# A graph network kernel: the place one-hots of layer 1 take their column numbers from PSUM

### What is the reference?

```python
def gcn_conv(x, edge_index, edge_weight, W, b, num_nodes):        # layers 0 and 1 of the kernel
    row, col = edge_index[0], edge_index[1]
    deg = segment_sum(edge_weight, col)
    dis = where(deg > 0, rsqrt(deg), 0.0)
    norm = dis[row] * edge_weight * dis[col]
    xl = x @ W
    return segment_sum(xl[row] * norm[:, None], col) + b

def gated(x, edge_index, W1, b1, W2, b2, gamma, beta):             # layer 2 of the kernel
    src, tgt = edge_index
    h = relu(concatenate([x[src], x[tgt]], 1) @ W1 + b1)
    w = sigmoid(h @ W2 + b2)[:, 0]
    attended = x + segment_sum(w[:, None] * x[src], tgt)
    return layernorm(attended) * gamma + beta

h = relu(layernorm(x))
x = x + relu(gcn_conv(relu(gcn_conv(h, ...W1, b1)), ...W2, b2)) + h
h = relu(layernorm(x))
x = x + gated(h, ...)
```

### What does the change do?

Ahead of layer 1's work TensorE multiplies `ident` by `iota` once, into the first 128 columns of bank 6, and the place one-hots of layer 1 compare with these instead of with `iota` in SBUF. VectorE waits for this matmul once before it begins the layer's work. Layer 0 and all other one-hots keep reading `iota` from SBUF.

```diff
--- before.py
+++ after.py
@@ -362,6 +362,7 @@
 
         s_lines = [sem(f"s_lines{j}") for j in range(BUFS)]
         s_one = sem("s_one")
+        s_iota = sem("s_iota")
         s_weighed = sem("s_weighed")
         s_hotP = sem("s_hotP")
         s_got = sem("s_got")
@@ -1089,6 +1090,7 @@
                         pe.wait_ge(s_scaled, GROUPS)
                     else:
                         pe.wait_ge(s_rows, WINDOWS)
+                        pe.matmul(bank[6][:, 0:P], ident[:, :], iota[:, :], start=True, stop=True).then_inc(s_iota, 1)
                     binned = [(8, turned), (2, ranks_of((2,), True)), (4, sorts(0)), (6, sorts(1))] * (layer == 0)
                     sweep(pe, PARTS * PAIRS, [(lag, got)] + binned + [(0, tiles), (lag + 1, scattered)]
                           + [(0, ranks_of((0, 1), False))] * (layer == 0), PARTS)
@@ -1736,8 +1738,9 @@
                 def hots_of(i, c):
                     wait(dve, s_scat, windows_until(i, c - BUFS) + layer * PAIRS * WINDOWS)
                     size = PART_SIZES[c]
+                    numbers = iota if layer == 0 else bank[6][:, 0:P]
                     dve.tensor_tensor(hotP(c % BUFS)[:, 0:size * P].rearrange("p (w f) -> p w f", f=P),
-                                      iota[:, :].unsqueeze(1).to_broadcast([P, size, P]),
+                                      numbers[:, :].unsqueeze(1).to_broadcast([P, size, P]),
                                       localS[:, ds(i * WINDOWS + PART_FIRST[c], size)].unsqueeze(2).to_broadcast(
                                           [P, size, P]), ALU.is_equal).then_inc(s_hotP, 1)
 
@@ -1920,6 +1923,8 @@
                 elif lane is main and layer < 2:
                     if layer == 0:
                         dve.wait_ge(s_streamed, 1)
+                    else:
+                        dve.wait_ge(s_iota, 1)
                     binned = [(7, keep), (0, members), (1, ranked_first), (3, ranked_last), (5, second)] * (layer == 0)
                     sweep(dve, PARTS * PAIRS, [(lag + 3, folded), (lag, ones_of), (lag + 1, hots_of), (2, bases_of),
                                                (2, adds), (0, builds)] + binned, PARTS)
```

### What did one profiled run look like?

How to read it: one execution, slowest core, us unless ns; L and a number is a source line. 1 busy time by engine, 2 the same in 40 slices (tenths; PEclk the granted TensorE clock), 3 DMA queues, 4 the chain that set the end, 5 groups by cost and what they waited for, 6 DMA issues and landing times.

```text
span 2372.3 us, 62360 instructions
## 1 busy us (share of the span) xinstructions
PE 1968.3 (83%) x16750; PEld 1714.0 (72%) x16750; DVE 1608.7 (68%) x4840; ACT 987.2 (42%) x3370; POOL 1484.8 (63%) x1420
## 2 busy tenths in 40 slices
PE   3445899999899978999899887589998899889895
PEld 2223788788788868888788776477777778777775
DVE  5996776776777665565555557567676677667676
ACT  0302444445454443333333326344444444444444
POOL 0407767677677407777777740767677777777770
PEclk9685999999999989999999988799999999999998
DMA  3011322222232233333333323656666666666651
GB/s 93 0 51 48 84 76 76 80 76 76 74 81 76 65 88 93 99 92 95 93 89 97 90 57 117 168 161 167 163 167 173 167 169 165 161 165 167 172 153 58
DMA packets 233601, 257.57 MB, mean 109 GB/s; under 512 B 65120, under 2 KB 200552, under 8 KB 233448
## 3 DMA queue, kind: packets, MB, share of 16 engines
q0 software_dynamic: 53312, 128.54, 20.6%
q1 hardware_dynamic: 180136, 127.44, 19.8%
HBM read 235.29 MB, written 19.84 MB: 108 GB/s over the span
## 4 chain that ended last, share of the span: by engine, by line
PE 39%; issue 16%; POOL 15%; DMA 13%; DVE 10%; DVEq 4%; SPq 1%; ACT 1%; POOLq 0%; ACTq 0%
POOL msg L767 14%; DMA msg<-rows,picked 12%; PE bank L961 6%; PE bank L972 6%; PE bank L1063 4%; PE bank L1036 4%; PE bank L1041 3%; PE bank L952 3%; PE bank L1007 3%; PE bank L1026 3%; PE bank L1066 2%; PE bank L1080 2%; DVEq L1690 2%; DVE raw L1775 2%; PE bank L991 1%
## 5 line engine op out<-in xcount | busy, mean ns | idle before, releaser
L767 POOL DMA_INDIRECT msg<-rows,picked x1372 | 1436.3, 1047 | 604.9 <-issue 375.4
L1198 ACT ACTIVATE kept<-bank,weightS 128x128 f32<-128x128 f32 x1372 | 382.1, 373 | 646.5 <-PE bank L961 595.8
L961 PE MATMUL bank<-tables 128*128 128x128 f32 x2744 | 382.3, 292 | 17.2 <-issue 9.3
L961 PEld LDWEIGHTS bank<-tables 128*128 128x128 f32 x2744 | 342.9, 201 | 52.1 <-issue 18.4
L972 PE MATMUL bank<-tables,kept 64*128 64x128 f32 x5488 | 366.7, 281 | 14.1 <-DVE S L1753 12.7
L972 PEld LDWEIGHTS bank<-tables,kept 64*128 64x128 f32 x5488 | 324.3, 188 | 42.8 <-ACT kept L1198 18.9
L952 PE MATMUL bank<-hot,msg 128*128 128x128 f32 x1568 | 257.8, 294 | 86.5 <-DMA msg<-rows,picked 44.6
L952 PEld LDWEIGHTS bank<-hot,msg 128*128 128x128 f32 x1568 | 212.5, 198 | 126.2 <-issue 87.5
L1739 DVE TENSOR_TENSOR tables<-iota,localS 128x768 f32<-128x768 f32 x224 | 217.5, 971 | 57.3 <-PE bank L972 56.9
L1036 PE MATMUL bank<-msg,ident 128*128 128x512 f32 (+1 forms) x336 | 164.5, 572 | 99.2 <-DMA msg<-rows,picked 98.9
L1733 DVE TENSOR_SCALAR tables<-lines,partIndex 128x768 f32<-128x768 bf16 x224 | 143.6, 641 | 148.0 <-DMA lines<-lists 122.4
(11 more groups left out here) (276 smaller groups left out, 2821.3 us busy)
## 6 DMA issues: line engine op xcount, KB each, us to landing
lines<-lists SPq DMA_DIRECT2D x245, 192.0 KB
msg<-rows,picked POOLq DMA_INDIRECT x1372
bwin<-brows SPq DMA_DIRECT2D x224, 64.0 KB
rows<-tables SPq DMA_DIRECT2D x28, 448.0 KB, 3.1
kept<-places SPq DMA_DIRECT2D x84, 128.0 KB
wT<-lists SPq DMA_DIRECT2D x49, 192.0 KB
kept<-places SPq DMA_DIRECT2D x84, 96.0 KB
lines<-lists SPq DMA_DIRECT2D x35, 224.0 KB
```

The lines of the kernel that those rows point to most:

```text
L767: pool.indirect_dma_start(out=msg[:, slot, 0:width], out_offset=None, in_=table[:, :], in_offset=bass.IndirectOffsetOnAxis(ap=picked[:, n, ...
L961: pe.matmul(got_bank(n, k), oneT(c % BUFS)[:, at:at + P], T[:, w, :], start=True, stop=True).then_inc(s_got, 1)
L1198: act.activation(kept[:, w % KEPT, :], got_bank(n, k), ACT.Copy, scale=weightS[:, ds(i * WINDOWS + w, 1)]).then_inc(s_evac, 1)
```

### How fast was the old version?

| | before |
|---|---|
| median of 3 runs | 2381.64 us (2371.83 to 2390.2) |
| profiled execution, its own time / its span | 2374.11 / 2372.3 us |
| granted TensorE clock, mean of the span | 0.93 |
| TensorE matmul / weight load busy | 1968.3 us (83%) / 1714.0 us (72%) |
| VectorE busy | 1608.7 us (68%) |
| ScalarE busy | 987.2 us (42%) |
| GpSimd busy | 1484.8 us (63%) |
| gathers (L767), all layers | 1372, 1436.3 us, mean 1047 ns |
| place one-hot (L1739), layers 0 and 1 | 224, 217.5 us, mean 971 ns |
| list one-hot (L1733), layers 0 and 1 | 224, 143.6 us, mean 641 ns |

### What did the forecast say?

Layer 1 was taken to go at the pace of GpSimd's gathers: 2381.6 us, less 12 us for holds lifted from them, plus 1 us for the filling and later start, gave 2371 us, range 2358 to 2385.

### Did it help?

The edit saved 0.97% of the run time.

| | before | after |
|---|---|---|
| median | 2379.09 us (2371.83 to 2390.2, 4 runs) | 2357.65 us (2351.24 to 2360.19, 4 runs) |
| ratio, 95% interval | | 0.9903 (0.9876 to 0.9931) |
| profiled execution, its own time / span | 2374.11 / 2372.3 us | 2358.86 / 2357.1 us |
| granted TensorE clock, mean of the span | 0.93 | 0.925 |
| first gather of layer 1 begins | 883.6 us | 881.9 us |

The kernel is 21.4 us faster, and the gathers of layer 1, which reach to about 1400 us of the span before, take 21.3 us less. That the two agree so closely is chance, since one is a difference of medians and the other of two single executions. Ahead of the gathers little moved: layer 1 begins 1.7 us earlier.

A forecast was written before the change was run, and what follows sets the result against it.

The forecast's parts named there:

- GpSimd sets the pace of the layer: Layer 1: 76 gathers of 1.01 us, 0.30 us ahead of each, fill 99.6 us, the whole stretch.
- The hold, and that PSUM lifts it: Layer 1 gathers wait for place one-hots with both inputs in SBUF; one input in PSUM removes about 16 us of excess.
- a quarter of the gain is given back to them, to the builds and to TensorE: Layer 1: earlier gathers meet list one-hots or builds more often, TensorE stops some; a quarter off 16 us leaves 12 us.
- Something given back to TensorE: Layer 1: TensorE, with 9% left, stops some of the earlier gathers; part of the quarter taken off.
- The 3.7 us that the prediction read as waiting for TensorE: Layer 1: in 300 us GpSimd waited 3.7 us for TensorE.
- A PSUM input costs VectorE 0.05 us more: Layer 1's 112 place one-hots each 0.05 us longer: 6 us on an engine 57% busy.
- The strongest way to the other side: Layer 1: hold not tied to input's place; 112 place one-hots 0.3 us longer, 34 us, a third on the path: 2393 us.
- 1 for the filling: Start of layer 1: the filling matmul and VectorE's later start cost under 1 us.
- the 1% that was given the best chance: Whole kernel: a time within 1% of the kernel before, chance 0.84.

The follow-up runs named there:

- the last run: Kernel before, with layer 1's list one-hots comparing the list in SBUF with partition numbers in PSUM, place one-hots unchanged: 2369.88 us, ratio 0.9988 (0.9970 to 1.0006).
- second profile: Profile of the changed kernel run again, nothing further changed, beside three other kernels on one chip: 2355.12 us, ratio 0.9912 (0.9882 to 0.9943) against the kernel before.

### Why the cause was right and the gain was sized too small

The main cause: before the change, a gather that GpSimd began while VectorE was in a place one-hot (L1739, the one that the change touches) stood still until that one-hot ended, because both of its inputs lay in SBUF; 58 of layer 1's 392 gathers waited so. Layer 1 goes at the pace of the gathers, so all of that was time of the kernel. With one input in PSUM the hold is gone: the time that layer 1's gathers take above 0.943 us each fell from 28.1 to 6.5 us, from first to last they took 496.1 us instead of 517.4, and the kernel 2357.65 us instead of 2379.09, a ratio of 0.9903 (0.9876 to 0.9931). With the bank filled and waited for but the numbers read from SBUF the ratio was 1.0001 (0.9981 to 1.0020), and on that chip the layer's gathers took 519.2 us against 500.1 in the changed kernel.

**GpSimd sets the pace of the layer: right.** The prediction read that from 76 gathers of 1.01 us and 0.30 us ahead of each in 100 us. After, 79 gathers of 0.965 us fill the same stretch. With the place one-hot cut from 966 to 284 ns, on top of the change, VectorE had 76 us less to do and the layer's gathers took 500.3 us against 500.1 in the changed kernel on the same chip: VectorE's time isn't what is waited for.

**The hold, and that PSUM lifts it: right.** The excess under the place one-hot fell from 16.1 to 0.3 us. A place one-hot with both inputs in SBUF but of 128 columns instead of 768 gave the gain as well, 0.9877 (0.9848 to 0.9906), so what costs is how long VectorE holds GpSimd off. VectorE has less work there too, but with the numbers in PSUM the short one-hot gave 0.9897 and the whole one 0.9912 on the same chip. One timeline row of the kernel before is enough to see it: the gather that began at 1008.76 us took 1.26 us, so it ended at 1010.02; 0.81 us before, at 1009.21, lies the end of the one-hot (1008.25 + 0.95 = 1009.20). Undisturbed it takes 0.94 us, and with one of the place one-hot's inputs in PSUM the 92 gathers that fell into it lost 0.3 us between them. That it is SBUF which the gather is held off, as the prediction read it, is the author's reading: the runs show when gathers are held, and that one-hots with an input in PSUM held none to speak of (0.3 us for the 92 gathers under place one-hots, nothing under the list one-hots of the last run), not what is shared.

**The list one-hots (L1733, which the change leaves alone) keep their holds, and a quarter of the gain is given back to them, to the builds and to TensorE: wrong, and this is the step that sized it too small.** The prediction took 27 us of excess (28.1 by the full timelines), gave 60% of it to the place one-hot (16 us; 16.1 of 28.1 measured, 57%), and took a quarter off because earlier gathers would meet list one-hots and builds more often or be stopped by TensorE: 12 us. The share was well read. The builds did take more, 3.3 us instead of 1.6 (4.1 in a second profile). But the list one-hots' part did not grow; it fell with the other, from 8.0 to 1.8 us (4.0 in the second profile). Most of it was one chain with the place one-hot's. A gather let go at the end of a place one-hot ends 0.81 us later, and the next begins 0.30 us after that, 1.11 us behind the one-hot; VectorE, with its add and its builds done, is by then often a quarter of a microsecond into its next list one-hot, and the gather stands for 0.24 us again. In the kernel before, 26 of the 41 gathers that met a list one-hot came right behind one that a place one-hot had held, and they lost 5.6 of the 8.0 us. These rows of it show the repeat:

```profile
1080.99 0.95 DVE L1739 TENSOR_TENSOR tables<-iota,localS 128x768 f32<-128x768 f32 x1
1081.64 1.11 POOL L767 DMA_INDIRECT msg<-rows,picked  x1 [0.31 <-issue]
...
1082.83 0.61 DVE L1733 TENSOR_SCALAR tables<-lines,partIndex 128x768 f32<-128x768 bf16 x1
1083.06 1.20 POOL L767 DMA_INDIRECT msg<-rows,picked  x1 [0.30 <-issue]
1084.19 0.96 DVE L1739 TENSOR_TENSOR tables<-iota,localS 128x768 f32<-128x768 f32 x1 [0.75 <-PE bank L972]
1084.56 1.40 POOL L767 DMA_INDIRECT msg<-rows,picked  x1 [0.30 <-issue]
...
1091.26 1.23 POOL L767 DMA_INDIRECT msg<-rows,picked  x1 [0.30 <-issue]
1092.79 1.19 POOL L767 DMA_INDIRECT msg<-rows,picked  x1 [0.30 <-issue]
1094.29 1.20 POOL L767 DMA_INDIRECT msg<-rows,picked  x1 [0.30 <-issue]
```

A gather of about 1.2 us, held by a list one-hot, lies between two that a place one-hot held. The excess that went is 28.1 - 6.5 = 21.6 us (17.5 in the second profile), not 12. The other way round it holds too: with the list one-hots freed of their hold and the place one-hots left as they were, the list's part went to zero and the place one-hot's rose from 16.1 to 26.7 us, 27.1 in all, and the ratio was 0.9988 (0.9970 to 1.0006); the list one-hots are 0.31 us longer in that kernel, and how much of the rise is due to that isn't told apart. So the two lines' excesses were not two costs that can be taken off one by one. How much of the list's part stays is not settled by the chain alone: other gathers meet list one-hots instead, and with the place one-hot cut to one window, its numbers in PSUM, they lost 5.8 us there. A run that shifts only the distance between the gathers and the list one-hots wasn't made.

**Something given back to TensorE: nothing.** The waits ahead of layer 1's gathers that TensorE ended rose from 4.9 to 7.0 us, and its own busy share from 90.83 to 92.87 of 100 us. But none of these waits is longer than the 0.3 us that lie ahead of every gather: the mean idle time before one was 0.305 us in both kernels. The 3.7 us that the prediction read as waiting for TensorE were no cost either.

**A PSUM input costs VectorE 0.05 us more: wrong, without effect.** The place one-hot took 966 ns instead of 973.

**The strongest way to the other side, that the hold does not depend on where the input lies and reading PSUM makes the one-hot 0.3 us longer: both halves fell**, by the 0.3 us of excess left and the 966 ns.

The range, 2358 to 2385 us, was missed by 0.35 us at its lower end. The forecast, 2371 us, was 13.4 us too high: 10.4 because the gain was 21.4 us and not 12 less 1 for the filling, and 2.5 because it started from 2381.6 us, the median of three runs of the kernel before, where four have 2379.09; the rest is rounding. 2357.65 us is 0.9% below 2379.09, within the 1% that was given the best chance.

### What carries over to other kernels?

In layer 1 GpSimd's gathers set the pace: 76 of them and the 0.30 us ahead of each filled 99.6 of 100 us. What held them was found in the timeline, from the gathers that took longer than the shortest ones, 0.94 us. The end of such a gather less its undisturbed remainder, 0.81 us, was compared with the ends of VectorE's instructions; for the 54 gathers of over 1.00 us under the place one-hot the two agreed to 0.02 us, and that match named the instruction that held them. The same look is worth taking at another kernel's gathers before anything is changed.

Here the remedy was to read one of the instruction's two SBUF inputs from PSUM: the excess under the place one-hot fell from 16.1 to 0.3 us, at the price of one matmul and a bank's 128 columns, and the place one-hot took 966 ns instead of 973. With the list one-hots' numbers in PSUM instead, the excess under them fell from 8.0 us to nothing, but they took 971 ns, 0.31 us longer, and the place one-hots' excess rose to 26.7 us.

So add up the excess of all gathers, not only of those under the instruction that is changed. Here 26 of the 41 gathers that met a list one-hot came right behind one that a place one-hot had held, and the change took 21.6 us of excess, where the place one-hot alone had 16.1. And before cutting such an instruction in two, read at what distance the gathers begin in it. Here the four that gained from the cut began 0.38 to 0.50 us into the pair, before its first piece of 0.56 us ended; 60 began 0.50 us or later and waited until its end, and the ratio was 0.9987 (0.9963 to 1.0011).

### What did the runs show of the hardware?

- Of two instructions with both inputs in SBUF, one right behind the other, each held for itself here. With the place one-hot in two pieces of 0.56 us, a gather that began 0.38 us into the pair at 1236.42 us was let go at 1236.98, where the first piece ended. One that began 0.49 us into the pair at 1200.52 took 0.94 us, and the pair 1.08 instead of 1.02.
- A list one-hot, with one input in SBUF and none in PSUM, held too, 0.24 us at the gather that began 0.24 us into its 0.61; behind it, with the place one-hot begun 0.09 us before its end, gathers were let go at the end of the list one-hot. In the kernel before one began at 999.39 us and took 1.05, so it was let go at 999.63, and the list one-hot ran from 999.01 to 999.63 and the place one-hot from 999.54 to 1000.49. One that began at 935.11, 0.29 us into a list one-hot, took 2.00 us, to the end of the place one-hot behind it. Why it wasn't let in is open. Open too is why some gathers are late that begin ahead of a list one-hot: one from 979.82 us took 1.13, and the list one-hot began at 980.21.
- A gather that began first hardly held a place one-hot up: one ran from 1057.36 to 1058.30 us, and the place one-hot from 1057.47 took 0.96 us, beside 0.95. Where both began at 1018.40 us, the gather took 0.94 and the place one-hot 0.99. A list one-hot was held up in one case and not in another: with a gather begun at 1053.55, the one from 1054.02 took 0.85 us, beside 0.61, but with a gather begun at 1090.02, the one from 1090.18 took 0.62.
